# Blocks written out, activation buffers swapped per block, and the last dense product inside the next block's first layer

**Profiler page.** How to read it: one execution, slowest core, us unless ns; L and a number is a source line. 1 busy time by engine, 2 the same in 40 slices (tenths; PEclk the granted TensorE clock), 3 DMA queues, 4 the chain that set the end, 5 groups by cost and what they waited for, 6 DMA issues and landing times. The chain is left out here.

```text
span 1852.3 us, 27440 instructions
## 1 busy us (share of the span) xinstructions
PE 1556.0 (84%) x8341; PEld 1241.4 (67%) x8378; DVE 1237.8 (67%) x2990; ACT 824.3 (44%) x1317; POOL 505.5 (27%) x427
## 2 busy tenths in 40 slices
PE   2498999999998989994599999997619999999960
PEld 2387877777786878873488877786515666666640
DVE  6656556575656666524789999999445666666648
ACT  4444435253534443414366866666513333333323
POOL 0011203030302121312244455556531111111123
PEclk8699999999999999997799999999858999999985
DMA  7110303020212121113000011112357111111127
GB/s 287 35 53 2 110 2 101 12 87 25 73 39 73 39 65 47 56 44 131 1 6 18 26 44 47 35 35 98 106 174 325 49 48 49 48 49 48 43 93 293
DMA packets 69317, 135.04 MB, mean 73 GB/s; under 512 B 9144, under 2 KB 46320, under 8 KB 65952
## 3 DMA queue, kind: packets, MB, share of 16 engines
q1 hardware_dynamic: 61760, 100.59, 16.0%
q0 software_dynamic: 6528, 17.97, 2.7%
q10 hardware_dynamic: 864, 14.16, 1.8%
HBM read 77.79 MB, written 54.89 MB: 72 GB/s over the span
## 5 line engine op out<-in xcount | busy, mean ns | idle before, releaser
L423 PE MATMUL bank<-ha_hi,h1w 128*128 128x512 f32 x512 | 200.7, 392 | 9.6 <-DVE ha_lo L711 9.6
L423 PE MATMUL bank<-hb_lo,h2w 128*128 128x512 f32 x512 | 200.4, 391 | 2.0 <-issue 2.0
L423 PE MATMUL bank<-hb_hi,h2w 128*128 128x512 f32 x512 | 200.8, 392 | 0.0
L423 PE MATMUL bank<-ha_lo,h1w 128*128 128x512 f32 x512 | 199.4, 389 | 0.0
L560 ACT ACTIVATE f<-bank,vecs 128x512 f32<-128x512 f32 x128 | 87.2, 689 | 235.9 <-PE bank L423 228.2
L1855 POOL DMA_INDIRECT expert_rows<-y,dest_i x72 | 69.0, 959 | 352.7 <-ACT y L1986 352.7
L1907 PE MATMUL bank<-experts,xT_hi 128*128 x288 | 163.2, 567 | 0.0
L423 PE MATMUL bank<-yt_hi,w 128*128 128x512 f32 x256 | 110.0, 430 | 41.9 <-issue 34.5
L354 POOL TENSOR_SCALAR o<-o,mv,r2a 128x256 f32<-128x256 f32 x32 | 40.6, 1280 | 379.4 <-ACT r2a L528 379.4
L1969 ACT ACTIVATE xT_hi<-bank 128x256 fp32r<-128x256 f32 x72 | 27.6, 384 | 215.3 <-PE bank L1881 186.4
L423 PEld LDWEIGHTS bank<-ha_hi,h1w 128*128 128x128 f32 x512 | 96.1, 188 | 32.3 <-DVE ha_lo L711 12.6
(11 more groups left out here) (399 smaller groups left out, 4593.8 us busy)
## 6 DMA issues: line engine op xcount, KB each, us to landing
experts<-expert_weights ACTq DMA_DIRECT2D x6, 2304.0 KB, 22.2
piece<-in_m_dram SPq DMA_DIRECT2D x48, 256.0 KB, 2.9
expert_weights<-piece_hi SPq DMA_DIRECT2D x48, 256.0 KB, 2.0
rows<-routed_rows SPq DMA_DIRECT2D x72, 130.0 KB, 2.0
fy<-expert_rows SPq DMA_DIRECT2D x8, 1024.0 KB, 14.5
expert_weights<-piece_lo SPq DMA_DIRECT2D x48, 128.0 KB, 2.0
routed_rows<-fill SPq DMA_DIRECT2D x41, 130.0 KB, 2.4
experts<-expert_weights SPq DMA_DIRECT2D x2, 2304.0 KB, 12.2
```

The source lines that it names most:

```text
L423: last = mm(dst[:, :], a, y, start=n == 0, stop=n == 2 * n_k - 1)
```

**Timings so far.**

| what | value |
|---|---|
| median of 3 runs | 1847.99 us (1844.36 to 1854.27) |
| profiled execution, its own time | 1854.08 us |
| its span, granted TensorE clock | 1852.3 us, 0.929 |
| busy over the span: PE, PEld, DVE, ACT, POOL | 1556.0, 1241.4, 1237.8, 824.3, 505.5 us |
| first layer 4 matmul starts, last one starts | 155.7 us, 836.9 us |
| barrier between the first and the second part is passed | 852.4 us |
| granted clock in 150 to 240, 420 to 510, 510 to 600, 600 to 690 us | 0.98, 0.96, 0.98, 1.00 |
| 128x512 matmuls of layers 2 and 3 start this far apart | 0.23 us |
| 64 matmuls of layer 4 in one block | 7.7 us |
| TensorE waiting for `ha_lo` in the first part | 9.6 us, 7 times |
| DVE, scaling two 128x256 tiles out of PSUM | 0.76 us |

**Computes.**

```python
x = L0_attn_x                                        # (4, 1024, 256) fp32
x = x + layernorm(L0_attn(layernorm(x)))             # gated recurrence
x = x + layernorm(L0_ffn(layernorm(x)))
x = x + layernorm(L1_attn(layernorm(x)))             # time mixing and channel mixing
x = x + layernorm(L1_ffn(layernorm(x)))              # 8 experts, 2 per token

def L0_attn(x):
    normed = layernorm(x) * gamma + beta
    z = sigmoid(normed @ Wg.T + bg)
    c = normed @ Wc.T + bc
    h[t] = (1 - z[t]) * h[t-1] + z[t] * c[t]         # over 1024 steps, per sequence
    return h + x

def L0_ffn(x):                                       # weights -1, 0, 1 and a scale per row
    h = silu(tlin(x, w1)) * tlin(x, w2)              # 256 -> 1024
    h = gelu(tlin(h, h1))                            # 1024 -> 1024
    h = gelu(tlin(h, h2))                            # 1024 -> 1024
    return tlin(h, w3)                               # 1024 -> 256
```

**Change tried.** TensorE tests the flag once; in the fast branch all 8 blocks are written out, and in the slow one (the other branch) a loop takes two blocks per turn. ScalarE and VectorE have all blocks written out. `ha` and `hb` change their roles from block to block. Layer 4 of a block stands behind the first two chunks of the next block's layer 1. The final normalization and residual sum of a block (`ffn_add`) are VectorE's instead of GpSimd's, and stand at the start of the next block's layer 2. The parts of the next block's recurrence stand between other chunks than before.

```diff
@@ -339,35 +339,16 @@
...
                     pool.wait_ge(w_ld, m * 16 + 16)
-                    if not (isinstance(m, int) and m == 0):
+                    if not (isinstance(e, int) and e == 0 and k == 0):
                         pool.wait_ge(w_st, m * 32)
...
-            def ffn_out(b, n):
-                pool.wait_ge(s_r4, b + 1)
-                pool.sem_inc(s_pool_on)
-                for t in range(TPB):
-                    last = nc.gpsimd.tensor_scalar(o2[:, t, :], o2[:, t, :], mv2[:, t, 0:1], r2a[:, t:t + 1], SUB, MUL)
-                last.then_inc(s_on, 1)
-                pool.wait_ge(s_on, b + 1)
-                pool.wait_ge(s_xa, b + 1)
-                nc.gpsimd.tensor_tensor(o2[:, :, :], o2[:, :, :], xa[n][:, :, :], ADD).then_inc(s_o2, 1)
-            assert EXP == NBLK
-            for n in range(2):
-                split_expert(n)
-                ffn_out(n, n)
-            with pool.Fori(1, NBLK // 2) as i:
-                for n in range(2):
-                    split_expert(i * 2 + n)
-                    ffn_out(i * 2 + n, n)
+            split_expert(0)
+            with pool.Fori(1, EXP) as i:
+                split_expert(i)
...
@@ -424,39 +405,45 @@
...
-            def layer1(b, fast):
-                pe.wait_ge(s_ylo, b * DC + DC)
-                for m in range(HC):
+            def h_in(b, par):
+                return ((ha_hi, ha_lo), (hb_hi, hb_lo))[par]
+            def layer1(b, ms, fast):
+                for m in ms:
+                    if m == 0:
+                        pe.wait_ge(s_ylo, b * DC + DC)
+                    if m < 2 and not first_block(b):
+                        pe.wait_ge(s_g3, (b - 1) * HC + 6 + 2 * m)
                     if m >= 2:
...
-            def layer2(b, ms, fast):
+            def layer2(b, par, ms, fast):
                 for m in ms:
...
                         pe.wait_ge(s_g2, b * HC + m - 3)
-                    group(ff[m % 4], h1w, m, ha_hi, ha_lo, HC, fast,
+                    group(ff[m % 4], h1w, m, *h_in(b, par), HC, fast,
                           (lambda k: pe.wait_ge(s_f1lo, b * HC + k + 1)) if m == 0 else None).then_inc(s_l2, 1)
-            def layer3(b, ms, fast):
+            def layer3(b, par, ms, fast):
                 for m in ms:
...
                         pe.wait_ge(s_g3, b * HC + m - 3)
-                    group(ff[m % 4], h2w, m, hb_hi, hb_lo, HC, fast,
+                    group(ff[m % 4], h2w, m, *h_in(b, 1 - par), HC, fast,
                           (lambda k: pe.wait_ge(s_g2lo, b * HC + k + 1)) if m == 0 else None).then_inc(s_l3, 1)
-            def layer4(b, fast):
+            def layer4(b, par, fast):
                 for t in range(TPB):
...
                             pe.wait_ge(s_g3lo, b * HC + k + 1)
-                        for x in (ha_hi, ha_lo):
+                        for x in h_in(b, par):
                             a, y = x[:, k, t * P:(t + 1) * P], w3[:, k, :]
...
@@ -464,6 +451,33 @@
...
                         last.then_inc(s_l4, 1)
+            def first_block(b):
+                return isinstance(b, int) and b == 0
+            def block_work(b, par, fast):
+                layer1(b, (0, 1), fast)
+                if not first_block(b):
+                    layer4(b - 1, 1 - par, fast)
+                layer1(b, range(2, HC), fast)
+                if isinstance(b, int) and b == NBLK - 1:
+                    layer2(b, par, range(HC), fast)
+                    layer3(b, par, range(HC), fast)
+                    layer4(b, par, fast)
+                    return
+                layer2(b, par, range(0, 5), fast)
+                p1_transpose(b + 1)
+                layer2(b, par, range(5, 7), fast)
+                p1_gates(b + 1, 0)
+                layer2(b, par, range(7, 8), fast)
+                layer3(b, par, range(0, 1), fast)
+                p1_gates(b + 1, 1)
+                layer3(b, par, range(1, 3), fast)
+                p1_back(b + 1)
+                layer3(b, par, range(3, 7), fast)
+                ffn_transpose(b + 1)
+                layer3(b, par, range(7, 8), fast)
...
@@ -477,29 +491,15 @@
...
-            def both(layer, *args):
-                with pe.If(needs_split == 0):
-                    layer(*args, True)
-                with pe.Else():
-                    layer(*args, False)
-            with pe.Fori(0, NBLK - 1) as i:
-                both(layer1, i)
-                both(layer2, i, range(0, 4))
-                p1_transpose(i + 1)
-                both(layer2, i, range(4, 6))
-                p1_gates(i + 1, 0)
-                both(layer2, i, range(6, 8))
-                p1_gates(i + 1, 1)
-                both(layer3, i, range(0, 4))
-                p1_back(i + 1)
-                both(layer3, i, range(4, 8))
-                ffn_transpose(i + 1)
-                both(layer4, i)
-            both(layer1, NBLK - 1)
-            both(layer2, NBLK - 1, range(8))
-            both(layer3, NBLK - 1, range(8))
-            both(layer4, NBLK - 1)
+            with pe.If(needs_split == 0):
+                for b in range(NBLK):
+                    block_work(b, b % 2, True)
+            with pe.Else():
+                block_work(0, 0, False)
+                with pe.Fori(0, NBLK // 2 - 1) as i:
+                    block_work(i * 2 + 1, 1, False)
+                    block_work(i * 2 + 2, 0, False)
+                block_work(NBLK - 1, (NBLK - 1) % 2, False)
...
@@ -536,7 +536,9 @@
...
-            def layer1(b, first=False):
+            def layer1(b):
+                hi = (ha_hi, hb_hi)[b % 2]
                 def silu(m):
...
@@ -545,12 +547,12 @@
...
                 for m in range(HC):
-                    if m == 2 and not first:
-                        roots(b - 1, s_v4, s_r4, v2a[:, :], r2a[:, :])
                     if m + 1 < HC:
                         silu(m + 1)
+                    elif b >= 1:
+                        roots(b - 1, s_v4, s_r4, v2a[:, :], r2a[:, :])
                     act.wait_ge(s_f1, b * HC + m + 1)
-                    fn(ha_hi[:, m, :], f2[:, m % 2, :], ACT.Copy).then_inc(s_f1hi, 1)
+                    fn(hi[:, m, :], f2[:, m % 2, :], ACT.Copy).then_inc(s_f1hi, 1)
...
@@ -585,24 +587,24 @@
...
-            def step(i, first=False):
-                layer1(i, first)
-                layer2(i, range(0, 2))
+            for i in range(NBLK - 1):
+                layer1(i)
+                layer2(i, range(0, 3))
                 p1_roots(i + 1)
-                layer2(i, range(2, 4))
+                layer2(i, range(3, 5))
                 p1_affine(i + 1)
-                layer2(i, range(4, 6))
+                layer2(i, range(5, 7))
                 p1_gates(i + 1, 0)
-                layer2(i, range(6, 8))
+                layer2(i, range(7, 8))
+                layer3(i, range(0, 1))
                 p1_gates(i + 1, 1)
-                layer3(i, range(0, 4))
-                p1_out(i + 1)
-                layer3(i, range(4, 8))
+                layer3(i, range(1, 3))
+                roots(i + 1, s_vo, s_ro, v1a[:, 0, :], r1a[:, 0, :])
+                layer3(i, range(3, 4))
+                roots(i + 1, s_v2, s_r2, v1a[:, 1, :], r1a[:, 1, :])
+                layer3(i, range(4, 7))
                 ffn_in(i + 1)
-            step(0, True)
-            with act.Fori(1, NBLK - 1) as i:
-                step(i)
+                layer3(i, range(7, 8))
             layer1(NBLK - 1)
...
@@ -612,7 +614,7 @@
...
-            p1, p2, p3, p4 = Steps(dve, s_p1, 16), Steps(dve, s_p2, 3), Steps(dve, s_p3, 3), Steps(dve, s_p4, 2)
+            p1, p2, p3, p4 = Steps(dve, s_p1, 16), Steps(dve, s_p2, 3), Steps(dve, s_p3, 4), Steps(dve, s_p4, 2)
...
@@ -693,22 +695,32 @@
...
-            def layer1(b, first=False):
-                for m in range(HC):
-                    if m == 2 and not first:
-                        ffn_out(b - 1)
+            def layer1(b):
+                def product1(m):
                     dve.wait_ge(s_l1b, b * HC + m + 1)
...
                         dve.wait_ge(s_f1lo, b * HC + m - 1)
+                    elif b >= 1:
+                        dve.wait_ge(s_g3lo, b * HC + m - 1)
                     stt(f2[:, m % 2, :], ff[2 * (m % 2) + 1][:, :], vec("w2_s", m), act2[:, m % 2, :], MUL, MUL).then_inc(s_f1, 1)
-                    if m:
+                product1(0)
+                product1(1)
+                low1(b, 0)
+                low1(b, 1)
+                if b >= 1:
+                    ffn_out(b - 1)
+                for m in range(2, HC):
+                    product1(m)
+                    if m > 2:
                         low1(b, m - 1)
...
             def low1(b, m):
+                hi, lo = ((ha_hi, ha_lo), (hb_hi, hb_lo))[b % 2]
                 dve.wait_ge(s_f1hi, b * HC + m + 1)
-                tt(ha_lo[:, m, :], f2[:, m % 2, :], ha_hi[:, m, :].bitcast(fp32), SUB).then_inc(s_f1lo, 1)
```

(90 more changed lines are left out.)

**Predicted.** The prediction took TensorE to set the pace in the first part. From 1848 us it took 42 for loop jumps and clock and 4.5 at the part's end, and added 2 for VectorE: about 1804 us, range 1789 to 1824.

**Effect.** Run time went down by 0.93%.

| | before | after |
|---|---|---|
| median | 1853.19 us (7 runs, 1844.36 to 1857.17) | 1833.32 us (7 runs, 1832.21 to 1834.22) |
| ratio of the times | | 0.9907, 95% interval 0.9891 to 0.9924 |
| span of the profiled execution | 1852.3 us | 1832.5 us |
| barrier between first and second part passed | 852.4 us | 831.4 us |

The change makes the kernel 0.9% faster, about 20 us where 44 were forecast; the range of 1789 to 1824 us does not hold the time. All of the difference lies in the first part.

A forecast was written before the change was run, and what follows sets the result against it.

The forecast's parts named there:

- 0.3 us per block for VectorE's new work: Layers 1 and 2, first part: VectorE's added scaling, statistics and final sum cost 0.3 us per block, 2 us in all.
- The rival: Layer 1, fifth chunk: late VectorE adds 52 us, ending near 1854 us; within 0.5% had 0.05, slower 0.03.
- the sum: Whole kernel: 1848 - 42 - 4.5 + 2, about 1804 us.
- The tests and jumps: TensorE's block edges, first part: removing six jumps back wins 29 us of standing and 13 us of clock, 42 us.
- The small waits: TensorE's waits on the low halves, first part: about 1.4 us a block, said to stay.
- The end of the part: End of first part: POOL's 4.83 and 2.34 us become about 2.5 us on VectorE, 4.5 us won.

**Why the prediction was wrong.**

**The outcome and its main cause.** The kernel went from 1853.19 to 1833.32 us, a ratio of 0.9907. Two large effects stand against each other. Taking TensorE's flag tests out of the blocks is worth 45 us: done alone in the kernel before, with the loop kept, it gave 1809.25 us against 1853.95 us. About 40 us of what the whole change could bring are given back by a new wait of TensorE, 3.8 us in each of seven blocks, 26.7 us, with half clock behind it. With one pair of operations swapped on ScalarE, the copy of chunk 1's high half ahead of the activation of chunk 2 (chunks counted from 0), the wait is gone and the kernel takes 1793.2 us against 1848.73 us, 0.9688 of the time before; against the 0.9907 of the change that is 41 us. The rest of the change is worth some 13 us (0.9757 with the tests alone taken out, 0.9688 with the whole change and the swap), so that about 20 us are left.

That the kernel came out faster by over 0.5%, which had been given 0.92, is right in sign and no more: what it won, 45 and 13 us, was more than the 41 us that the wait took back.

**The step that failed: 0.3 us per block for VectorE's new work.** The prediction said that VectorE is busy under two thirds of the time and so allowed 2 us for scaling and statistics between chunks 1 and 2 of layer 1. Measured were 26.7 us of waits, and in the seven stretches of 20 us that hold the waits and what follows them the clock was 0.91 once and 0.83 six times, 20 us times (0.09 + 6 x 0.17), 22 us more. VectorE's work was sized well: about 3.9 us (262.32 to 266.24). What was missed is when it may begin. VectorE first computes the low half of chunk 1. That needs ScalarE's high half. ScalarE has the activation of chunk 2 ahead of it in its queue. That needs TensorE's chunk 2, which the change put behind layer 4, 7.7 us of matmuls. So VectorE stood idle for 8.49 us and began to scale 3 us after the product's last matmul. The same work, at the same place, makes TensorE wait for no product once ScalarE copies the high half first (1793.2 us), and 1.1 us in all once VectorE computes the low half of chunk 1 behind that work (1794.29 us). The Trainium skill says, on the page "PSUM — Partial Sum Buffer", section "Engine vs sequencer instructions", that the queues of ScalarE, VectorE and GpSimd are strict FIFO; the trace agrees, with a copy whose input was ready at 252.6 us and which ran at 261.06 us, behind an activation. A busy share cannot show this; a walk through three queues can, and the diff had all three.

**The rival had the size.** The prediction named a wait of 4 us in each of seven blocks and 3.5 us of clock behind each as the strongest way to no gain, 52 us in all. It measured 49 us (26.7 + 22). It laid it to VectorE coming late, did not trace what VectorE would wait for, and gave 0.08 to all that is not faster by over 0.5%. Its end, 1854 us, missed because more was won elsewhere than the sum said: 1833.32 less 49 is 1784 us, 18 us under the 1802 that the sum gives without a cost for VectorE.

**The tests and jumps: right in size, wrong in cause.** The prediction took 42 us off for six jumps back, 29 us of standing and 13 us of clock. Its 4.9 us of standing for each were not one wait: from 330 to 420 us in the kernel before, TensorE waited 3.1 us with "issue" as the reason, 1.4 us for the low half `ha_lo` and 0.4 us for `yn`. The jump back is not the cost: with a loop of two blocks per turn on TensorE two jumps cost 0.2 us together, and with a loop of one block and no tests inside, the next block starts 0.12 us after the start of the last matmul. The cost came with the flag test and the jump over the slow branch around each layer. Taking only those away gave 45 us: 24 us of waits with "issue" as the reason, 9.3 us of waits for `ha_lo`, 12 us of clock, which is 1.00 from 150 to 780 us then; the waits for `f` and `yn` rose by 3.7 us. Writing the blocks out on top of that gave 1808.49 against 1809.25 us, nothing. The instruction queue moved 12 packets in the 90 us from 150 to 240 us in the kernel before, and 1 with the tests taken out. From 358 to 362 us, around one of the 3.1 us that TensorE stood, it moved two in the kernel before. With the blocks written out it moved 3 from 150 to 240 us, and TensorE does not stand. The Trainium skill says, on the page "Runtime: NRT & Kernel Launch", section "Instruction fetch mechanics", that a taken branch to a target outside the fetched window waits for a DMA. The packets fit that, but no run ties the standing to them. The page gives this as one reason to prefer full unrolling, which 1808.49 against 1809.25 us does not bear out here. The body of the cheap loop of two blocks has about as many matmuls and transposes written in it as the dear one had with both branches (864 against 816), so its length alone is not the cause. Which of the tests and jumps costs the 3.1 us is open: the number of jumps in a row at the edge (over the slow branch of layer 4, back, into the next fast branch) was not varied.

**The small waits did not stay.** The prediction said that about 1.4 us a block for the low halves stay, but six of these waits were already in the 29 us that it took off. From 19.7 us in the kernel before, all waits of TensorE for other engines in layer 1 and for `yn` fall to 1.2 us, leaving out the new one. Those for `ha_lo` went with the tests already (9.6 to 0.3 us). Those for `f`, 8.5 us with the tests alone taken out, are 0 with the swap and also 0 with layer 4 put back and its scaling and statistics right behind it. What took those for `f` away was not tried by itself: the blocks written out on ScalarE and VectorE, the statistics moved out of layer 1 or behind its second chunk, or the new places of the recurrence. These waits, 7.3 us in the kernel before, and two more with "issue" as the reason outside the six edges, 4.6 us, are the largest terms that the sum did not have. They are about as large as the 11 us between the 1804 us of the forecast and the 1793.2 us of the kernel with the swap; that is read from the traces and was not tested.

**The end of the part: right.** From VectorE's scaling of the second half of the last dense product to the barrier it was 15.2 us (837.21 to 852.37) and is 9.7 us (821.68 to 831.42), 5.4 us won where 4.5 were forecast. The normalization and the sum took 2.61 us on VectorE for 7.17 us on POOL, 4.56 us of it; most of the rest is that half of the statistics (0.75 us for 1.41) is left behind that scaling.

**The sum.** The barrier between the parts came 21.0 us sooner. Behind the first wait, 15.4 us before and 15.2 us now, TensorE stood 43.4 us before (21.1 + 2.6 with issue as the reason, 19.7 for other engines) and stands 27.9 us now (26.7 of it new): 15.5 us won; the clock went from 12 to 22 us lost, 10 us given; the end won 5.4 us and block 0 started 1.6 us sooner. That makes 12.5 us. Each wait also shows about 0.16 us less than it costs, since a 128x512 matmul is drawn 0.39 us long at a pace of 0.23 us; there were 35 waits behind the first and are 9, another 4 us. Some 4 us are not placed.

**What the parts are worth.** The move of layer 4 did not pay here: with layer 4 back at its old place, the rest of the change kept, the kernel took 1793.78 us, within its interval as fast as the kernels with the moved product and the wait removed (1793.2 and 1794.29 us), and it has no such chain of waits to undo.

**What to carry to other kernels.**

When an operation moves on one engine, follow every queue past it: for each instruction of the others that stands at the new place, ask what is ahead of it in its own queue and what that one waits for. A mean busy share says nothing on this. And when a gap says "issue" beside both a loop's jump and a test inside the loop, take them away one at a time before paying for written-out code: here one test ahead of the loop, in place of seven in every turn, gave all of the 45 us, and writing out gave nothing more.

**What the runs showed of the hardware.**

- The jump back of a TensorE loop of 432 or 864 matmuls cost between 0 and 0.2 us, where tests with both branches inside the loop stood 3.1 to 3.4 us at the block edge.
- Behind a wait of 3.8 us the matmuls ran at the lower of the two clock levels in six of seven blocks for about 7 us, by estimate (a mean of 0.83 over 20 us is 6.8 us at half rate); behind the 3.1 us waits of the kernel before, in the six edges, the mean clock of 25 us was 0.93 three times, 0.86 twice and 1.00 once. In the kernel before with one test, whose longest wait behind the first was 1.2 us, it stayed at 1.00. Behind waits of about 2 us it went either way: a wait of 2.00 us was followed by the lower level (0.83 over 10 us) and one of 2.28 us was not (1.00), both in the kernel with the low half of chunk 1 moved on VectorE.
- VectorE's `tensor_scalar` of 128x256 fp32, four in a row, took 2.34 to 2.70 us in the three blocks in which GpSimd operations ran at the same time and 1.38 us in the four in which none did (the kernel with the swap on ScalarE), and where that stretched the way to `yn`, TensorE waited up to 2.3 us.
